# Attention matmuls that read one head's 32 partitions in place of a padded copy of the keys

## The edit

The padded copies `alone` and their work on GpSimd are gone. `Kf` keeps four groups in place of two, and the maxima and scores read it directly: a matmul now takes only the 32 partitions `strip` of its own head, both of the weights and of the moving operand. The mask matmuls still span 128 partitions; they are moved behind all strip matmuls of a unit (one bank of maxima, one bank pair of scores). In cross, the four mask matmuls of a maxima bank become one.

```diff
-        Qr, Kf, Qf = sb("Qr", [P, NG, S], F16), sb("Kf", [P, 2, S], F16), sb("Qf", [P, NG, S], F16)
+        Qr, Kf, Qf = sb("Qr", [P, NG, S], F16), sb("Kf", [P, NG, S], F16), sb("Qf", [P, NG, S], F16)
...
-                def keys_alone(b, i):
-
-                    pool.wait_ge(sm["kf_done"], f["group"] + b * NG + i + 1)
-                    nc.gpsimd.tensor_tensor(
-                        alone[ph][:, i, :, 0:kw], Kf[:, i % 2, 0:kw].unsqueeze(1).to_broadcast([P, GH, kw]),
-                        c16[:, K_HEAD:K_HEAD + GH].unsqueeze(2).to_broadcast([P, GH, kw]), ALU.mult)\
-                        .then_inc(sm["alone_done"], 1)
...
-                    nc.vector.tensor_scalar(Kf[:, i % 2, 0:kw], sel_bank[:, 0:kw], qconst[:, NG:NG + 1], None, ALU.add)\
+                    nc.vector.tensor_scalar(Kf[:, i, 0:kw], sel_bank[:, 0:kw], qconst[:, NG:NG + 1], None, ALU.add)\
...
                 def maxima(b, i, j, first=0, last=None):
                     if j == 0 and first == 0:
 
-                        pe.wait_ge(sm["alone_done"], f["group"] + b * NG + i + 1)
+                        pe.wait_ge(sm["kf_done"], f["group"] + b * NG + i + 1)
                     for u, (g, t0, tiles, w) in chunk(mu, MAX_CHUNK[ph], j)[first:last]:
                         take_bank(at(max_use, ph, f["max"], b, i, u))
                         bank = ring_bank[:, bank_of(max_use, ph, f["max"], b, i, u)]
+                        strip = slice(32 * g, 32 * (g + 1))
                         for t in range(t0, t0 + tiles):
-                            dst = bank[:, (t - t0) * w:(t - t0 + 1) * w]
-                            last = nc.tensor.matmul(dst, Qr[:, i, t * P:(t + 1) * P], alone[ph][:, i, g, 0:w],
-                                                    start=True, stop=(ph != "cross"))
-                            if ph == "alibi":
-
-                                last = nc.tensor.matmul(dst[:, t * P:w], ident16, c16[:, K_MASK:K_MASK + w - t * P],
+                            last = nc.tensor.matmul(bank[:, (t - t0) * w:(t - t0 + 1) * w],
+                                                    Qr[strip, i, t * P:(t + 1) * P], Kf[strip, i, 0:w],
+                                                    start=(t == t0), stop=(ph == "late"), skip_group_check=True)
+                        if ph == "alibi":
+                            for t in range(t0, t0 + tiles):
+
+                                last = nc.tensor.matmul(bank[:, (t - t0) * w + t * P:(t - t0 + 1) * w], ident16,
+                                                        c16[:, K_MASK:K_MASK + w - t * P],
                                                         start=False, stop=True, skip_group_check=True)
-                            elif ph == "cross":
-                                last = nc.tensor.matmul(dst, ident16, pen[:, b, t, :], start=False, stop=True)
+                        elif ph == "cross":
+                            last = nc.tensor.matmul(bank[:, 0:tiles * w], ident16,
+                                                    pen[:, b].rearrange("p t c -> p (t c)"),
+                                                    start=False, stop=True, skip_group_check=True)
...
                         for k, q0, c in stages[u // 2]:
                             for g, dst in heads:
-                                last = nc.tensor.matmul(dst[:, c:c + S - q0], alone[ph][:, i, g, k * P:k * P + m],
-                                                        Qf[:, i, q0:S], start=True, stop=(ph != "cross"))
+                                strip = slice(32 * g, 32 * (g + 1))
+                                last = nc.tensor.matmul(dst[:, c:c + S - q0], Kf[strip, i, k * P:k * P + m],
+                                                        Qf[strip, i, q0:S], start=(c == 0), stop=(ph == "late"),
+                                                        skip_group_check=True)
+                        for k, q0, c in stages[u // 2]:
                             for g, dst in heads:
                                 if ph == "alibi":
                                     last = nc.tensor.matmul(dst[:, c:c + P], ident16, c16[:, K_MASKT:K_MASKT + P],
                                                             start=False, stop=True, skip_group_check=True)
```

More of the change, by code:

```diff
@@ L48 @@
 R_SECOND, R_THIRD, R_ALL = R_COLS, R_COLS + 1, R_COLS + 2
-K_ID, K_QH, K_QL, K_KH, K_KL, K_MASK, K_MASKT, K_HEAD, K_COLS = 0, 128, 640, 1152, 1664, 2176, 2432, 2560, 2564
+K_ID, K_QH, K_QL, K_KH, K_KL, K_MASK, K_MASKT, K_COLS = 0, 128, 640, 1152, 1664, 2176, 2432, 2560
 E_Q, E_K, E_V, E_WI, E_WH, E_COLS = 0, 128, 256, 384, 768, 1152
@@ L253, in decoder @@
         sums = sb("sums", [P, S])
-        Qr, Kf, Qf = sb("Qr", [P, NG, S], F16), sb("Kf", [P, 2, S], F16), sb("Qf", [P, NG, S], F16)
+        Qr, Kf, Qf = sb("Qr", [P, NG, S], F16), sb("Kf", [P, NG, S], F16), sb("Qf", [P, NG, S], F16)
         Mneg = sb("Mneg", [P, 2, T, P], F16)
         probs = sb("probs", [P, 10, 2 * S])
-        alone = {ph: r.rearrange("p (i g s) -> p i g s", i=NG, g=GH) for ph, r in (
-            ("alibi", probs[:, 6:10].bitcast(F16).rearrange("p a b -> p (a b)")),
-            ("cross", probs[:, 6:10].bitcast(F16).rearrange("p a b -> p (a b)")), ("late", stage[:, 0:4096].bitcast(F16)))}
         row = probs[0:3, 3:5, :].rearrange("p a b -> p (a b)")[:, 0:R_ALL]
@@ L318, in decoder @@
         names = """x_in c_in m_in out_done row_part row_left ready_split up_high ready_pen ln_step xn_ready a_ready a_free high
-            s_ready s_free qsel_ready qr_done ksel_ready kf_done mt_ready qfin_done pv_done sums_taken v_staged alone_done
+            s_ready s_free qsel_ready qr_done ksel_ready kf_done mt_ready qfin_done pv_done sums_taken v_staged
             rec_done diag_ready x_added buffers_set gate_step gate_sub gate_exp gate_done silu_done hid_high hid_low w3_split
@@ L412, in stage_values, with step @@
                 m, tiles = (C, 1) if ph == "cross" else (P, T)
-                kw = C if ph == "cross" else S
-                def keys_alone(b, i):
-                    pool.wait_ge(sm["kf_done"], f["group"] + b * NG + i + 1)
-                    nc.gpsimd.tensor_tensor(
-                        alone[ph][:, i, :, 0:kw], Kf[:, i % 2, 0:kw].unsqueeze(1).to_broadcast([P, GH, kw]),
-                        c16[:, K_HEAD:K_HEAD + GH].unsqueeze(2).to_broadcast([P, GH, kw]), ALU.mult)\
-                        .then_inc(sm["alone_done"], 1)
-                def step(b, i, select=True):
+                def step(b, i):
                     n = b * NG + i
@@ L429, in step @@
                     nc.gpsimd.tensor_copy(Vone[0:m, i % 2, 0:tiles, :, 0:DH], src).then_inc(sm["v_staged"], 1)
-                    b2, i2 = b + (i + 2) // NG, (i + 2) % NG
                     if ph != "late":
-                        if select:
-                            keys_alone(b2, i2)
                         if ph == "cross":
@@ L438, in step @@
                     for u in range(units):
-                        if u == 2 and select:
-                            keys_alone(b2, i2)
                         pool.wait_ge(sm["s_free"], CREDIT + f["pair"] + n * units + u + 1)
@@ L447, in step @@
                             .then_inc(sm["diag_ready"], 1)
-                keys_alone(0, 0)
-                keys_alone(0, 1)
                 pool.wait_ge(sm["a_free"], CREDIT + f["max"])
@@ L456, in stage_values @@
                 for i in range(NG):
-                    step(B - 1, i, i < NG - 2)
+                    step(B - 1, i)
             pool.wait_ge(sm["c_in"], 112)
@@ L471, in _ @@
                     pool.wait_ge(loaded[3], 16)
-                if ph == "late":
-                    pool.wait_ge(sm["ready_split"], w_ready["moe"])
                 if ph in KINDS:
@@ L1364, in scores @@
                                     last = nc.tensor.matmul(dst[:, c:c + S - q0], ident16[0:C, 0:C], penT[:, b, :],
-                                                            start=False, stop=True)
+                                                            start=False, stop=True, skip_group_check=True)
                         last.then_inc(sm["s_ready"], 1)
@@ L1714, in lay_out @@
     k16[:, K_MASKT:K_MASKT + P] = later.T
-    for gg in range(GH):
-        k16[32 * gg:32 * (gg + 1), K_HEAD + gg] = 1
     k32 = np.zeros((P, 2 * P + NG + 1), np.float32)
```

## What the kernel has to compute

```python
x = x + _L0_attn_ref(_layernorm(x), ...)            # "alibi": causal, position bias
x = x + _L0_xattn_ref(_layernorm(x), ctx, ctx, mask, ...)  # "cross": 77 keys, padding mask
x = x + _L0_ffn_ref(_layernorm(x), ...)             # mixture of experts
x = x + _L1_attn_ref(_layernorm(x), ...)            # "late": softmax first, causal mask after
x = x + _L1_xattn_ref(_layernorm(x), ctx, ...)      # slots
x = x + _L1_ffn_ref(x, ...)                         # quantised feed-forward

# alibi
scores = jnp.einsum('bhqd,bhkd->bhqk', q, k) / math.sqrt(D) + bias[None]
scores = jnp.where(causal[None, None], scores, -jnp.inf)
out = jnp.einsum('bhqk,bhkd->bhqd', jax.nn.softmax(scores, axis=-1), v)
# cross
scores = jnp.where(mask[:, None, :, :] == 0, -jnp.inf, q @ k.T / sqrt(DK))
# late
alpha = jnp.where(causal, jax.nn.softmax(scores, axis=-1), 0)
Y = jnp.einsum('bhqk,bkhd->bqhd', alpha, V)
```

## Where the time went without the edit

| | |
|---|---|
| measured time, median of 3 (lowest to highest) | 1096.28 us (1095.56 to 1099.47) |
| profiled execution, span | 1092.9 us |
| TensorE matmul busy | 912.3 us, 83%, 7058 instructions |
| VectorE / ScalarE / GpSimd busy | 727.9 / 523.9 / 333.3 us |
| chain that ended last | PE 55%, issue 21%, DVE 11%, POOL 7%, ACT 5% |
| maxima, late (128x512), count, mean of one | 256, 389 ns |
| scores, late (128x512), count, mean of one | 256, 383 ns |
| GpSimd key copy, alibi and cross / late, mean of one | 2151 / 3600 ns, 32 / 16 times |

### One profiled run, no edit

How to read it: one execution, slowest core, us unless ns; L and a number is a source line. 1 busy time by engine, 2 the same in 40 slices (tenths; PEclk the granted TensorE clock), 3 DMA queues, 4 the chain that set the end, 5 groups by cost and what they waited for, 6 DMA issues and landing times.

```text
span 1092.9 us, 19198 instructions
## 1 busy us (share of the span) xinstructions
PE 912.3 (83%) x7058; PEld 448.2 (41%) x7061; DVE 727.9 (67%) x1467; ACT 523.9 (48%) x692; POOL 333.3 (30%) x331
## 2 busy tenths in 40 slices
PE   1789999996788886999986799999999668889267
PEld 0345555554444443666654233333333233333123
DVE  7677777765544445888885777777777464444965
ACT  2235455552344532555554255555556546757122
POOL 6323223321123331000001366656665311020322
PEclk9999999998799985999998899999999969898755
DMA  9000000000000000000000000000000000000001
GB/s 311 7 1 1 1 1 0 1 2 1 1 1 1 1 1 1 1 1 1 0 0 1 0 1 1 1 2 1 0 1 1 1 1 0 0 0 0 0 1 39
DMA packets 3269, 10.55 MB, mean 10 GB/s; under 512 B 618, under 2 KB 1003, under 8 KB 2875
## 3 DMA queue, kind: packets, MB, share of 16 engines
q1 hardware_dynamic: 3208, 9.71, 2.6%
HBM read 8.66 MB, written 1.05 MB: 9 GB/s over the span
## 4 chain that ended last, share of the span: by engine, by line
PE 55%; issue 21%; DVE 11%; POOL 7%; ACT 5%; DMA 0%; POOLq 0%; DVEq 0%; SPq 0%; ACTq 0%
PE sum_bank L1406 11%; PE ring_bank L1324 9%; PE pair_bank L1188 9%; PE pair_bank L1357 7%; PE sum_bank L1188 4%; PE sel_bank L1188 4%; PE ring_bank L1188 4%; DVE Mneg L861 2%; DVE O L792 2%; PE ring_bank L1417 2%; POOL diag L444 2%; ACT probs L605 2%; POOL probs L493 1%; PE ring_bank L1328 1%; PE pair_bank L1364 1%
## 5 line engine op out<-in xcount | busy, mean ns | idle before, releaser
L861 DVE TENSOR_REDUCE Mneg<-ring_bank 128x1 f16<-128x512 f32 (+3 forms) x512 | 320.8, 648 | 111.0 <-PE ring_bank L1324 40.8
L605 ACT ACTIVATE probs<-pair_bank 128x1024 f32<-128x1024 f32 (+2 forms) x256 | 238.0, 968 | 149.3 <-PE pair_bank L1357 66.6
L418 POOL TENSOR_TENSOR probs<-Kf,c 128x2048 f16<-128x2048 f16 (+1 forms) x32 | 68.8, 2151 | 216.5 <-DVE Kf L833 216.5
L444 POOL TENSOR_TENSOR diag<-probs,seen 128x256 f32<-128x256 f32 x128 | 92.8, 730 | 87.0 <-ACT probs L605 86.2
L1324 PE MATMUL ring_bank<-probs,Qr 128*128 128x77 f16 (+3 forms) x512 | 106.0, 263 | 6.7 <-DVE Mneg L861 2.9
L1324 PE MATMUL ring_bank<-stage,Qr 128*128 128x512 f16 x256 | 99.2, 389 | 11.0 <-DVE Mneg L861 8.5
L1406 PE MATMUL sum_bank<-probs,Vone 128*9 128x128 f32 (+4 forms) x1024 | 89.5, 434 | 11.2 <-ACT probs L605 10.6
L406 POOL TENSOR_TENSOR rstd<-rstd,half 128x4 f32<-128x4 f32 x24 | 26.1, 1126 | 232.8 <-DVE rstd L783 232.8
L1357 PE MATMUL pair_bank<-Qf,stage 128*128 128x512 f16 x256 | 76.3, 383 | 0.0
L657 ACT ACTIVATE probs<-pair_bank 128x512 f32<-128x512 f32 x72 | 42.7, 593 | 67.1 <-PE pair_bank L1188 67.1
L1357 PE MATMUL pair_bank<-Qf,probs 128*128 128x512 f16 (+4 forms) x320 | 73.1, 316 | 0.8 <-ACT probs L605 0.8
(11 more groups left out here) (265 smaller groups left out, 1724.2 us busy)
## 6 DMA issues: line engine op xcount, KB each, us to landing
stage<-w_split_dram SPq DMA_DIRECT2D x1, 2304.0 KB, 16.3
w<-w_down_dram SPq DMA_DIRECT2D x1, 1152.0 KB, 18.6
x<-x_in_dram SPq DMA_DIRECT2D x4, 256.0 KB, 3.8
out_dram<-x SPq DMA_DIRECT2D x4, 256.0 KB, 2.3
c<-k_dram SPq DMA_DIRECT2D x1, 641.0 KB
diag<-pen_in_dram SPq DMA_DIRECT2D x1, 616.0 KB
probs<-penT_in_dram SPq DMA_DIRECT2D x1, 616.0 KB
we<-w_slots_dram SPq DMA_DIRECT2D x1, 576.0 KB, 19.5
```

What stands on the lines that cost most here:

```text
L418: nc.gpsimd.tensor_tensor(alone[ph][:, i, :, 0:kw], Kf[:, i % 2, 0:kw].unsqueeze(1).to_broadcast([P, GH, kw]), c16[:, K_HEAD:K_HEAD + GH]. ...
L444: nc.gpsimd.tensor_tensor(diag[:, u], probs[:, u].rearrange("p (r c) -> p r c", r=2)[:, :, k * P:(k + 1) * P], seen[:].unsqueeze(1).to_bro ...
L605: nc.scalar.activation(probs[:parts, slot].rearrange("p (a b) -> p a b", a=2)[:, :, 0:width], pair[:, :, 0:width], ACT.Exp, scale=SCALE).t ...
L861: nc.vector.tensor_reduce(Mneg[:, i % 2, t:t + tiles, 32 * g + M_ROW], src.rearrange("p (t k) -> p t k", t=tiles), AX.X, ALU.max, negate=T ...
```

## Expected

It took TensorE to bound alibi and late and to share the path in cross. Alibi +34 us, late -18 and -5 us, cross +5 us and stage starts -7 us made about +9 us: 1105 us, between 1073 and 1132 us.

## On the chip

Run time went up by 13.3%.

The changed kernel takes 1246.33 us (1235.34 to 1268.93) against 1095.92 us before: a ratio of 1.1335, 95% interval 1.1275 to 1.1395. It is slower by 13%, and the profiled execution has a span of 1248.1 us, 155.2 us more. The ratio leaves out the longest of the four runs, 1268.93 us, which lay 2.7% above the shortest.

A forecast was written before the change was run, and what follows sets the result against it.

The forecast's parts named there:

- TensorE bounds alibi and late: Alibi and late: TensorE busy 59.4 and 58.0 of 60 us at full clock, VectorE behind at 44 to 46 us.
- the scores of two heads would run side by side: A unit's two scores, in different strips and banks, overlap: 1.07 us saved a group in alibi, 1.72 us in late.
- each change between a strip and the full array costs about 0.1 us: TensorE loses about 0.1 us at each change; alibi has 32 changes a group, 3.2 us.
- The net of both in alibi: Alibi: 3.2 us of changes against 1.07 us saved, +2.1 us a group, times 16 groups +34 us.
- -1.1 us: Late: 1.72 us saved by overlapping scores against 0.6 us of changes, -1.1 us a group, -18 us.
- a third of 0.9 us more: Late: overlapping maxima save up to 0.9 us more a group, of which a third was counted: -5 us.
- the 0.6 us forecast: Late: without masks, only selections and transposes add about 6 changes a group, 0.6 us.
- full clock: TensorE's busy times in alibi and late were taken at full clock; no term for a lower clock.
- the copies on GpSimd aren't what counts: Alibi, late and cross: what counts is how the array spends its time, not the GpSimd copies.
- The 7 us that the starts of the stages were to gain: The copies leave the start of each stage, 2 to 4 us each: -7 us.
- the direction: Whole kernel: about +9 us, slower by over 0.5% at chance 0.53, faster by over 0.5% at 0.27.

## Review

### Why the prediction failed

The forecast was 1105 us, between 1073 and 1132; 1246.33 us were measured. The main cause: matmuls that read 32 of the array's 128 rows lower TensorE's granted clock, and everything on TensorE around them then takes longer. The mean clock of the whole execution fell from 0.912 to 0.767; as there are only two levels, that is (1 - 0.912) x 2 x 1092.9 = 192 us at the lower level before and (1 - 0.767) x 2 x 1248.1 = 582 us after. The same kernel with full rows in place of the strips takes 1.0008 times the time of before. With as many changes between strips and full rows, but every score, maximum and mask on full rows, alibi holds a clock of 1.00, and so does cross from its fourth group on; with strips of 64 rows alibi and late hold it; with all matmuls on one strip of 32, so that none overlap, alibi falls to 0.54. How much of the work runs on strips counts: with strips for the masks alone alibi held 1.00, while cross, where masks are half of the columns, fell to 0.50.

Point by point:

- That TensorE bounds alibi and late was right, and it made the loss so direct: TensorE was busy for 60.00 of 60 us in alibi and no other engine could hide any of it.
- That the scores of two heads would run side by side was right. In alibi the saving was put at 1.07 us a group; 1.23 us were measured, the difference between a run without overlap and the changed kernel, both at the full clock.
- That each change between a strip and the full array costs about 0.1 us was right: 32 changes were put at 3.2 us a group of alibi; in the trace after there are 33 more than before, and 2.76 us were measured twice, with the roles of masks and scores exchanged and with all strips in one place (14.80 us against 12.04 us both times). By the Trainium skill (TensorEngine Tiling (Array Packing), Tiling Modes, Key Properties) a change of the tiling mode drains TensorE; the trace before agrees, with 0.31 us from one matmul of 512 columns to the next across a change where 0.215 us is the rule.
- The net of both in alibi, +2.1 us a group, was +1.53 us at the full clock. In late -1.1 us, and a third of 0.9 us more, became -0.76 us (15.46 to 14.70 us): the changes cost 0.41 us, less than the 0.6 us forecast, but overlap gave 1.17 us instead of some 2 us. Part of it turned into waits for VectorE, which frees the banks of the maxima: TensorE's waits for it, in 180 us of late before and 185 us after, grew from 3.7 to 12.5 us (first line before, second after; who waited for whom, us in total, times, longest).

```profile
PE ring_bank L1324 <- DVE Mneg L861: 3.7, 12, 0.3
```
```profile
PE ring_bank L1299 <- DVE Mneg L836: 12.5, 24, 0.9
```

- The step that failed is a term that the sum didn't have. The prediction read "full clock" off the profile before and carried it over to matmuls with a quarter of the rows; every price in it was one of the full clock. In alibi the lower clock costs 3.50 us a group (13.57 to 17.07 us), more than twice what the changes and the overlap net. In cross it is the larger part too: a group took 6.6 us before, at most 7.6 us with the changes alone at the full clock, and 10.6 us after, of which at least 3 us are the clock's. In late, the gain of 0.76 us a group at the full clock, some 12 us over 16 groups, became a loss of 10.1 us.
- That the copies on GpSimd aren't what counts was not tested: the kernel before and the one with full rows in place of the strips both have them. In the trace before, no idle time of another engine is put down to a copy, which fits, but three copies of late, 10.0 us in all, lie on the chain that ended last. The 7 us that the starts of the stages were to gain are not to be seen; the stretch up to alibi's first sums got 12.8 us longer, at a mean clock of 0.72 from 40 to 100 us where it had been 0.94. What the copies alone are worth stays open.

Without the lower clock the steady groups would give, as an estimate, 16 x 1.53 us in alibi, at most 16 x 1 us in cross and 16 x -0.76 us in late: 12 to 28 us more than before, some 1108 to 1124 us, which lies in the range forecast. So the direction was forecast for a reason that holds, but that reason explains at most a fifth of the loss; most of the rest is the lower clock's.

The Trainium skill (TensorE: Matmul & The Clock Gate, Part 1: The HAM clock gate) says that the clock follows how busy TensorE has been. In alibi TensorE's busy row was full, 60.00 of 60 us, while the clock fell to its lower level over and over. The measurement decides: busy time as the profile counts it doesn't tell whether the clock will hold; how many rows the matmuls use has to be read beside it.

### What to carry to other kernels

Before a full-height matmul is cut down to the rows that carry data, ask what the clock will do: a padded operand whose other rows are zeros can be the faster one, since it can buy the full clock with rows that cost no time. Here matmuls of 512 columns that follow each other on one strip of 32 rows started 0.22 us apart at the full clock, as far as those of 128 rows. Strips gain where several run side by side with few full-height matmuls between them, as in late at the full clock (14.70 us a group for 15.46 us), but even late lost as a whole; whether four strips that fill the array together hold the full clock, no run shows. Strips that alternate with full matmuls pay about 0.1 us at every change. After any such change, look at the granted clock by stage first, since a mean over two levels hides both, and price the rest only within stretches of one level.

### What the hardware showed that was not expected

- Rows of zeros count for the clock: with padded copies, 96 of 128 rows of the keys multiply zeros, and alibi, cross and late run at 1.00; with the same scores from 32 rows alone, cross stays at 0.50 for all its steady groups.
- The same height can be enough in one part and not in another: strips of 64 rows held 1.00 in alibi and late and 0.50 in cross, where the matmuls of the kernel before were busy for 48.4 of 60 us only. How much the chip wants in use, the runs don't say.
- In alibi the two levels took turns so regularly, about 17 us each, that every second group took 18.08 us and the others 16.05 us; a single group's time would have been a poor sample.
